# One-core language-model tower: FFN weights kept on chip, its low-rank terms as extra products, and the next sequence's token layer, queries, keys and values placed elsewhere in the attention pass

## The chip, the core and the metric

The kernel runs on one core of one Trainium2 chip. A core has a matrix engine (TensorE, PE), a vector engine (VectorE, DVE), an activation engine (ScalarE, ACT), a general engine (GpSimd, POOL) and a sync engine whose queue (SP) issues the DMA transfers. Every engine runs its own instructions in order, and they wait for each other through semaphores. The metric is the device time in microseconds (us) of one execution.

## The reference

Four sequences of 512 token numbers (vocabulary and width 256) go through a token layer, 16-head attention and a feed-forward network (FFN):

```python
# token layer: e = one_hot(idx), pos = lower-triangular Toeplitz matrix made of v
h = tril((e @ Wq.T) @ ((pos @ e) @ Wk.T).T) @ (e @ Wv.T) + 0.001
# attention, 16 heads of 16, scores / 4, softmax over all 512 tokens
h = h + out_w @ attn(layernorm(h)) + out_b
# FFN, x = layernorm(h); even/odd = the 8 even and 8 odd ones of x's tokens 1..16, counted from 0
m1 = even[:4] x odd[:4]       # 1024 x 256, an outer product per pair of tokens (4 pairs of 256 x 256)
m2 = even[4:] x odd[4:]       # as 256 x 1024
h = h + (W2 + scale * m2) @ gelu((W1 + scale * m1) @ x + b1) + b2
```

m1 and m2 are built from the sequence itself, so the FFN's effective weights differ from sequence to sequence. They have rank 4.

## The kernel before

Everything stays transposed in 128-row tiles; a "split product" keeps fp32 accuracy by writing each operand as a high part plus a low remainder (both in the fast fp32r type) and running three products: high x high, high x low, low x high (L796). So nearly every operand costs a copy on ACT (the high part) and a subtraction on DVE (the low part).

The prologue loads and splits the weights and runs sequence 0's token layer. Then one hardware loop body (L1128) runs for sequences 0 to 2 and a last, shorter copy for sequence 3. A body does attention and FFN of sequence b and the token layer of sequence b+1. The order on each engine is written out by hand. A body has these parts on PE:

1. **Lead.** 24 of the 64 score blocks (L895, 80 rows x 512) are made only to get each row's maximum (`row_max`, DVE L615). Between them stand products of the next token layer: `qg_product` (L812), `ev_product` (L829), `mix_product` (L820). `max_bank` gives them three PSUM banks in turn, so PE is at most three blocks ahead of DVE.
2. **Attention loop**, 16 steps (group g of 4 heads, key block kb). Each step makes 4 transposed score blocks (`scoresT_block`, L943), which ACT turns into `probs` by Exp (L449), and one `weigh_values` (4 value products, L956, in `x8` rows of the trace). Steps 0 to 9 also carry the other 40 score blocks. Steps 10 to 13 carry one `att_product` of the next token layer each (L796 with `hidT`, `xT`), which DVE masks and splits (`att_split`).
3. **Behind the loop.** The last group is turned and normalised (`turn_out` L967, `normalise` L663/L665), turned again (`turn(1, xn, 1)` L867), projected (`project` L1033) and added to `h`; layer norm follows, with 1/std on POOL (L345). Between them PE makes the 4 `tok_product`s (30 products of 256 columns) of the next token layer.
4. **FFN.** DMA loads W1 and W2 anew (1 MB each, into `probs`). PE spreads 8 token rows over all partitions (`broadcast`, L1067); DVE folds scale * m1 and scale * m2 into the fp32 weights (`w1_fold` L720, `w2_fold` L729); ACT makes the high parts (L479, L486), POOL and DVE the low ones (L363, L738). Then 8 `up` products (6 of 512 columns each, L796) and 8 down products (12 of 256 columns each, L1107). Gelu is L498, the split of its result L492 (ACT) and L773 (DVE).
5. Within the FFN and after it the next sequence's token rows are normalised (`tok_n`, L588) and turned; `qk_product` makes the first two query/key tiles after the sixth down product, `value_products` and the other two tiles follow the last one. SP copies queries and keys into `q_stack` and `k_stack` (L248, L253; `first_stacks` for groups 0 and 1, 12 transfers), for which score block 0 waits.

The names `pool_a` (weights, attention matrix of the token layer), `hidT`, `xT` and `probs` are reused buffers.

Of the kernel before, what the change touches and what calls it, by code (L numbers as in the profile page):

```python
# [7 lines left out]
F32 = mybir.dt.float32  # L19
# [24 lines left out]
QK_AT = (0, 1)  # L44
# [8 lines left out]
RING = 2  # L53


def tower_kernel(nc, A):
    ctx = ExitStack()
    with ctx:
# [17 lines left out]
        woT = [sb(f"woT_{c}", [P, ND, D], F32R) for c in "hl"]  # L76
        qk_bias = sb("qk_bias", [P, 4])
# [6 lines left out]
        idx_row = sb("idx_row", [P, T], I32)  # L84
        idx_col_i = sb("idx_col_i", [P, (B + 1) * NT], I32)
        idx_col = sb("idx_col", [P, (B + 1) * NT])


        onehot = sb("onehot", [P, NT, D], F32R)
        onehotT = sb("onehotT", [P, ND, T], F32R)  # L90

        pool_a = sb("pool_a", [P, 8192], F32R)
        tok = sb("tok", [P, NT, D])
        tok_n = sb("tok_n", [P, NT, D])
        qk = [sb(f"qk_{c}", [P, 4, T], F32R) for c in "hl"]
        h = sb("h", [P, NT, D])
        xn = sb("xn", [P, NT, D])
        xT = [sb(f"xT_{c}", [P, ND, T], F32R) for c in "hl"]
# [14 lines left out]
        odd_scaled = sb("odd_scaled", [P, ND, 8])  # L113
        hidT = [sb(f"hidT_{c}", [P, RING, T], F32R) for c in "hl"]

# [90 lines left out]
        def f32(ap):  # L206
            return ap.bitcast(F32)
# [11 lines left out]
        def _(sp):  # L219
# [49 lines left out]
            def sequence(b, more):  # L269
# [30 lines left out]
                if more:  # L300
                    first_stacks(seq_waits(sp, b, 1))
# [872 lines left out]
```

## Time and profile before

| | us |
|---|---|
| time before, median of 3 runs | 542.27 (542.16 to 545.23) |
| the profiled execution, its span | 542.1 |
| prologue to the first transposed score block of sequence 0 | 75.5 |
| PE, DVE, ACT, POOL busy | 471.8, 350.1, 278.0, 77.2 |
| mean granted TensorE clock | 0.928 of 2.4 GHz |

The body repeats every 122.6 us (its loop ends at 130.36, 253.11 and 375.75 us, when the last `weigh_values` ends). A busy share says little here: overlapping matmuls are counted with their latency. What is read is where PE, which runs all of this in one order, stands still, and what ends that stillness.

### The profile page before, as it was taken

How to read it: one execution, taken by the hardware profiler on the slowest of the kernel's cores; microseconds unless marked ns; L12 is line 12 of the kernel's file. 1: busy time of each engine (PE TensorE's matmuls, PEld its weight loads, DVE VectorE, ACT ScalarE, POOL GpSimd, SP SyncE). 2: the span in 40 equal slices, each digit the busy share in tenths (PEclk: the TensorE clock that was granted, in tenths of full speed). 3: DMA queues.
4: the chain of work that ended last, by engine and by line, in shares of the span. 5: the costliest groups of instructions: out<-in, count | busy, mean ns of one | idle time of the engine just before them, and what ended most of it. 6: DMA issues, size and time to landing. Idle time of an engine off the chain costs nothing.

```text
span 542.1 us, 7894 instructions
## 1 busy us (share of the span) xinstructions
PE 471.8 (87%) x2520; PEld 324.1 (60%) x2520; DVE 350.1 (65%) x697; ACT 278.0 (51%) x505; POOL 77.2 (14%) x80
## 2 busy tenths in 40 slices
PE   4837899999799799999799799999799799997696
PEld 2735664455589564555689564555689555543586
DVE  3364696752787598752787688752687696732672
ACT  2311345676475246667465247666465115686372
POOL 3830000000240010000241020000242020000250
PEclk9877688999899999999899999999899957999799
DMA  7005903104001932104001942204000940304001
GB/s 224 0 1 75 119 2 48 15 1 157 1 1 32 161 41 42 18 1 155 0 0 24 156 53 36 24 1 155 0 0 18 144 54 23 39 1 156 1 1 39
DMA packets 15411, 27.40 MB, mean 51 GB/s; under 512 B 3232, under 2 KB 7200, under 8 KB 14368
## 3 DMA queue, kind: packets, MB, share of 16 engines
q1 hardware_dynamic: 15392, 27.16, 26.3%
q8 instruction: 10, 0.16, 0.1%
q14 instruction: 9, 0.07, 0.1%
HBM read 12.21 MB, written 2.10 MB: 26 GB/s over the span
## 4 chain that ended last, share of the span: by engine, by line
PE 62%; DVE 15%; DMA 9%; SPq 4%; issue 4%; ACT 4%; DVEq 1%; POOL 0%; ACTq 0%; POOLq 0%
PE bank L943 12%; PE bank L796 12%; PE bank L895 10%; PE bank L956 9%; DMA q_stack<-qk_l 8%; PE bank L1107 7%; DVE row_max L615 3%; PE bank L867 3%; SPq L248 2%; DVE probs L729 2%; PE bank L812 2%; DVE probs L720 2%; PE bank L1033 2%; SPq L253 2%; PE bank L829 2%
## 5 line engine op out<-in xcount | busy, mean ns | idle before, releaser
L615 DVE TENSOR_REDUCE row_max<-bank 128x1 f32<-128x512 f32 x256 | 160.6, 681 | 37.0 <-PE bank L895 36.9
L449 ACT ACTIVATE probs<-bank 128x512 f32<-128x512 f32 x256 | 139.1, 600 | 69.9 <-PE bank L943 69.3
L895 PE MATMUL bank<-k_stack,q_stack 80*128 80x512 f32 x256 | 113.0, 466 | 19.3 <-DMA q_stack<-qk_l 11.5
L943 PE MATMUL bank<-q_stack,k_stack 98*128 98x512 f32 x256 | 104.9, 442 | 0.6 <-DVE xT_l L556 0.5
L943 PEld LDWEIGHTS bank<-q_stack,k_stack 98*128 98x128 f32 x256 | 48.0, 197 | 61.0 <-ACT probs L449 39.0
L895 PEld LDWEIGHTS bank<-k_stack,q_stack 80*128 80x128 f32 x256 | 53.0, 210 | 48.1 <-DVE row_max L615 25.0
L956 PE MATMUL bank<-probs,v_ext 128*32 128x512 f32 x512 | 69.9, 619 | 2.7 <-ACT probs L449 2.7
L345 POOL TENSOR_TENSOR rstd<-var_eps,minus_half 128x4 f32<-128x4 f32 (+2 forms) x12 | 13.0, 1087 | 329.8 <-DVE var_eps L582 329.8
L1107 PE MATMUL bank<-pool_a,hidT_h 128*128 128x256 f32 x256 | 47.6, 286 | 2.9 <-DVE hidT_l L773 2.8
L796 PE MATMUL bank<-xT_h,pool_a 128*128 128x512 f32 x128 | 43.3, 394 | 2.8 <-POOL pool_a L363 2.8
L1107 PEld LDWEIGHTS bank<-pool_a,hidT_h 128*128 128x128 f32 x256 | 40.4, 191 | 6.4 <-issue 4.3
L593 DVE TENSOR_TENSOR xT_l<-bank,xT_h 128x512 fp32r<-128x512 f32 x24 | 16.3, 691 | 38.6 <-ACT xT_h L407 38.6
L1107 PE MATMUL bank<-pool_a,hidT_l 128*128 128x256 f32 x128 | 36.2, 283 | 0.0
L412 ACT ACTIVATE qk_h<-bank,qk_bias 128x512 fp32r<-128x512 f32 x16 | 11.0, 688 | 45.4 <-PE bank L796 45.4
L773 DVE TENSOR_TENSOR hidT_l<-probs,hidT_h 128x512 fp32r<-128x512 f32 x32 | 26.6, 841 | 11.6 <-ACT hidT_h L492 11.6
L498 ACT ACTIVATE probs<-bank,b_col 128x512 f32<-128x512 f32 x32 | 21.9, 684 | 17.8 <-PE bank L796 16.3
L796 PEld LDWEIGHTS bank<-xT_h,pool_a 128*128 128x128 f32 x128 | 24.1, 189 | 8.0 <-issue 3.5
L363 POOL TENSOR_TENSOR pool_a<-probs,pool_a 128x512 fp32r<-128x512 f32 x16 | 23.9, 1494 | 34.8 <-ACT pool_a L479 34.8
L492 ACT ACTIVATE hidT_h<-probs 128x512 fp32r<-128x512 f32 x32 | 20.1, 629 | 14.9 <-PE bank L1107 14.9
L599 DVE SCALAR_TENSOR_TENSOR qk_l<-bank,qk_bias,qk_h 128x512 fp32r<-128x512 f32 x16 | 12.0, 751 | 22.2 <-ACT qk_h L412 22.2
L796 PE MATMUL bank<-xT_l,pool_a 128*128 128x512 f32 x64 | 25.2, 393 | 0.0
L1107 PEld LDWEIGHTS bank<-pool_a,hidT_l 128*128 128x128 f32 x128 | 24.4, 191 | 0.0
(128 smaller groups left out, 718.2 us busy)
## 6 DMA issues: line engine op xcount, KB each, us to landing
k_stack<-qk_h SPq DMA_DIRECT2D x32, 128.0 KB, 4.3
q_stack<-qk_h SPq DMA_DIRECT2D x32, 128.0 KB, 5.3
probs<-in_w1T_dram SPq DMA_DIRECT2D x4, 1024.0 KB, 4.8
probs<-in_w2T_dram SPq DMA_DIRECT2D x4, 1024.0 KB, 4.8
k_stack<-qk_l SPq DMA_DIRECT2D x16, 128.0 KB, 3.9
q_stack<-qk_l SPq DMA_DIRECT2D x16, 128.0 KB, 5.7
out_dram<-h SPq DMA_DIRECT2D x16, 128.0 KB, 6.8
idx_row<-in_idx_dram SPq DMA_DIRECT2D x5, 256.0 KB, 7.3
```

Of the source, the lines that this page charges most:

```text
L363: pool.tensor_tensor(w1_now[1][:, :, cols], w1_full[:, :, cols], f32(w1_now[0][:, :, cols]), ALU.subtract).then_inc(S["w1_l"], 1)
L449: act.activation(probs_ring[:, s % PROBS, i, :], bank[scoresT_bank(n)], ACT.Exp, scale=float(HD) ** -0.5).then_inc(S["exped"], 1)
L492: act.activation(hidT[0][:, k % RING, :], gelu[:, k % GELUS, :], ACT.Copy).then_inc(S["hid_h"], 1)
L498: act.activation(gelu[:, k % GELUS, :], bank[UP[k % 4]], ACT.Gelu, bias=b1_col[:, k:k + 1])\
L593: dve.tensor_tensor(xT[1][:, j, :], bank[TURN[n][j]], f32(xT[0][:, j, :]), ALU.subtract).then_inc(S["xT_l"], 1)
L615: dve.reduce_max(row_max[:, g % 2, at:at + 1], bank[max_bank(n)], axis=AX.X)\
L773: dve.tensor_tensor(hidT[1][:, k % RING, :], gelu[:, k % GELUS, :], f32(hidT[0][:, k % RING, :]), ALU.subtract).then_inc(S["hid_l"], 1)
L796: last = pe.matmul(out, lhs(a, k), rhs(c, k), start=(n == 0), stop=(n == len(passes) - 1))
L895: pe.matmul(bank[max_bank(n)], q_stack[0:80, g % SLOTS, at + P * i:at + P * (i + 1)], k_stack[0:80, g % SLOTS, at:at + T], start=True, sto ...
L943: pe.matmul(bank[scoresT_bank(n)], k_stack[0:STK, g % SLOTS, T * i + P * kb:T * i + P * (kb + 1)], q_stack[0:STK, g % SLOTS, T * i:T * (i ...
L956: last = pe.matmul(bank[6][VW * i:VW * (i + 1), :], v_ext[:, kb, GH * g + i, :], probs_ring[:, s % PROBS, i, :], start=(kb == 0), stop=(kb ...
L1107: last = pe.matmul(bank[SUM[i]][:, 0:D], hidT[a][:, k % RING, P * i:P * (i + 1)], w2_now[c][:, k, :], start=(k == 0 and n == 0), stop=(k = ...
```

## The change

- The split FFN weights `w1` and `w2` are made once, in the prologue, from four staging buffers (ACT makes the high parts, POOL the low ones), and stay in SBUF. The loads, folds and splits of each sequence are gone, and so are the broadcasts.
- The rank-4 terms become products. `odd` (the 4 odd tokens, scaled, in high and low part, 80 columns) times x gives `low1` (6 products of 512 columns); each `up` gets one more product of 512 columns, `even1` x `low1` (`up_low`). On the way down, W2 gets 16 more columns (272 instead of 256) that hold the odd tokens; their sums `z` are copied, turned and split into `low2`, and 4 products of 256 columns with `even2` are added to the output. `even_rows` picks the even tokens with selection matrices (2 products of 256 and 8 of 64 columns).
- The token layer of the next sequence ends inside the loop: two `att_product`s in step 10, one each in steps 11 and 12, the `tok_product`s in steps 12 and 13; DVE instead of ACT copies them out, and takes statistics there. The turn of the token rows, two of the four query/key tiles and all values stand behind the loop, ahead of the FFN. The other two tiles come after the last down product, because `qk` has half its size now.
- `scoresT_bank` has four banks instead of five from block 44 on; ACT's copy of the first turned half of the attention output moves into step 15, before its last two Exps; layer norm is done for all four blocks at once; POOL makes the next `onehot`.

On PE, in loop steps 12 and 13, before (L943 transposed scores, L796 `att_product` 2 and 3, L956 `weigh_values`, L967 `turn_out`):

```order
L943 MATMUL bank<-q_stack,k_stack 128x512 x2
L956 MATMUL bank<-probs,v_ext 32x512 x4
L943 MATMUL bank<-q_stack,k_stack 128x512 x2
L796 MATMUL bank<-hidT_h,xT_h 128x128
L796 MATMUL bank<-hidT_l,xT_h 128x128
L796 MATMUL bank<-hidT_h,xT_l 128x128
L796 MATMUL bank<-hidT_h,xT_h 128x128
L796 MATMUL bank<-hidT_l,xT_h 128x128
L796 MATMUL bank<-hidT_h,xT_l 128x128
L943 MATMUL bank<-q_stack,k_stack 128x512 x2
L967 MATMUL bank<-one_r,attT 128x128 x4
```

and in the changed kernel (L1009 transposed scores, L857 `tok_product`, L1022 `weigh_values`, L1033 `turn_out`):

```order
L1009 MATMUL bank<-q_stack,k_stack 128x512 x2
L857 MATMUL bank<-ev_pool,hot 128x256 x9
L1022 MATMUL bank<-probs,v_ext 32x512 x4
L1009 MATMUL bank<-q_stack,k_stack 128x512 x2
L857 MATMUL bank<-ev_pool,hot 128x256 x9
L1009 MATMUL bank<-q_stack,k_stack 128x512 x2
L857 MATMUL bank<-ev_pool,hot 128x256 x12
L215 REGISTER_ALU
L1033 MATMUL bank<-one_r,attT 128x128 x4
```

The 30 token products moved in; the `att_product`s stand one to three steps earlier.

On DVE, from the layer norm behind the loop to the two low parts of the FFN's input x, before (L705 the low part of the token rows, L707 the 8 odd tokens, L720 a fold of W1, L593 the low part of x):

```order
L588 TENSOR_SCALAR xn<-h,mean_var,rstd 128x256
L191 REGISTER_ALU
L705 TENSOR_TENSOR hidT_l<-xn,hidT_h 128x256
L707 TENSOR_SCALAR odd_scaled<-bank,scale 128x16
L191 REGISTER_ALU
L711 SCALAR_TENSOR_TENSOR shift<-mean_var,rstd 128x3
L714 ISA
L720 SCALAR_TENSOR_TENSOR probs<-bank,odd_scaled,probs 128x256 x2
L191 REGISTER_ALU
L593 TENSOR_TENSOR xT_l<-bank,xT_h 128x512
```

and in the changed kernel (L634 `qk_low`, L757 shift, L764 the low part of the token rows, L769 to L783 the odd tokens, L640 values, L628 the low part of x, L791 `even1`, L796 `low1`):

```order
L757 SCALAR_TENSOR_TENSOR shift<-mean_var,rstd 128x4
L611 TENSOR_SCALAR xn<-h,mean_var,rstd 128x256 x2
L634 SCALAR_TENSOR_TENSOR qk_l<-bank,qk_bias,qk_h 128x512
L764 TENSOR_TENSOR hot<-xn,hot 128x256
L769 TENSOR_SCALAR odd_h<-bank,scale 128x160
L772 SCALAR_TENSOR_TENSOR odd_l<-bank,scale,odd_h 128x80 x2
L780 TENSOR_SCALAR w_h<-bank,scale 128x4x4 x2
L215 REGISTER_ALU
L783 SCALAR_TENSOR_TENSOR w_l<-bank,scale,w_h 128x4x4
```

Behind these rows come 2 value additions and then the two `xT_l`, which before stood behind one pair of folds.

The core of the diff (`...` for what is left out):

```diff
+        w1 = [sb(f"w1_{c}", [P, ND, HID], F32R) for c in "hl"]
+        w2 = [sb(f"w2_{c}", [P, NH, WX], F32R) for c in "hl"]
...
-                wait("pv_done", STEPS - PROBS + 1)
-                sp.dma_start(w1_full, A["w1T"]).then_inc(w1_in, 16)
-                wait("pv_done", STEPS - PROBS + 2)
-                sp.dma_start(w2_full, A["w2T"]).then_inc(w2_in, 16)
                 if more:
+                    wait("pv_done", STEPS)
+                    sp.dma_start(idx_row, A["idx"][b + 2].partition_broadcast(P)).then_inc(idx_in, 16)
                     first_stacks(seq_waits(sp, b, 1))
...
+            for n, (stage, w, part) in enumerate(FFN_STAGE):
+                pool.wait_ge(ffn_h, n + 1)
+                pool.tensor_tensor(part(w[1]), staged(n), f32(part(w[0])), ALU.subtract).then_inc(ffn_l, 1)
...
+                    first_used(b + 1)
+                    qk_high(wait_next, 2)
+                wait("z_turned", 1)
+                act.activation(low2[0:LR, :], bank[LOW2][0:LR, :], ACT.Copy).then_inc(S["low2_h"], 1)
...
-                        wait("exped", n - 2 if n < WIDE + 3 else n - 4)
+                        wait("exped", n - 2 if n < WIDE + 3 else n - 3)
...
+                        if (s, i) == (ATT_STEP + 2, 3):
+                            wait_next("att_l", 3)
+                            for n in (0, 1):
+                                tok_product(wait_next, n, TOK)
...
+                def up_low(k):
+                    pe.matmul(bank[UP[k % 4]], even1[0:LR, P * k:P * (k + 1)], low1[0:LR, :],
+                              start=False, stop=True).then_inc(S["hid_sum"], 1)
...
+                pe.wait_ge(ffn_l, 4)
+                up(0)
+                even_rows()
+                low1_rows()
+                up(1)
+                wait("even1_made", 1)
+                wait("low1_l", 1)
+                up_low(0)
...
+                if more:
+                    wait("gelu_made", NH)
+                    qk_product(2)
+                wait("z_made", 1)
+                for i in range(NT):
+                    last = pe.transpose(bank[LOW2][0:LR, P * i:P * (i + 1)], z_rows[:, i, :], ident[:, :])
+                last.then_inc(S["z_turned"], 1)
+                if more:
+                    qk_product(3)
+                wait("sum_added", NT)
+                wait("low2_l", 1)
```

## Rows read from the trace of the kernel before

**Rows 1.** Busy time by stretch; columns: stretch, its length, each engine's busy us.

```profile
core 0: us, PE busy (x) PEld busy (x) DVE busy (x) ACT busy (x) POOL busy (x), PEclk, DMA share, GB/s
175.30:200.76 25.46, 20.86 (x101) 15.77 (x99) 18.87 (x35) 7.49 (x13) 2.80 (x4) 0.93 0.81 114
200.76:233.39 32.63, 31.99 (x162) 16.41 (x163) 27.48 (x49) 22.59 (x44) 0.00 (x0) 1.00 0.18 25
233.39:253.11 19.72, 19.03 (x117) 9.54 (x113) 7.00 (x17) 14.03 (x27) 0.00 (x0) 1.00 0.19 62
253.11:276.89 23.78, 18.99 (x116) 16.22 (x113) 16.20 (x43) 13.05 (x23) 5.70 (x5) 0.93 0.09 37
276.89:297.94 21.05, 21.05 (x143) 19.33 (x144) 15.79 (x31) 12.19 (x20) 6.28 (x6) 1.00 0.05 14
420.33:443.65 23.32, 18.97 (x64) 10.92 (x62) 18.07 (x34) 1.64 (x3) 2.77 (x4) 0.77 0.87 115
443.65:496.31 52.66, 50.77 (x252) 25.53 (x251) 29.52 (x52) 36.37 (x71) 0.00 (x0) 0.91 0.19 40
496.31:520.33 24.02, 16.51 (x84) 13.74 (x83) 16.09 (x43) 11.63 (x19) 5.63 (x5) 0.86 0.08 35
520.33:538.06 17.73, 17.51 (x120) 16.00 (x120) 7.42 (x9) 8.33 (x14) 5.53 (x5) 1.00 0.00 1
```

**Rows 2.** Chain of work that ended last, one body: start, us, what.

```profile
255.53 1.08 PE bank L796 x9
...
288.43 0.87 PE bank L867 x8
289.30 2.87 PE bank L1107 x24
292.17 2.81 PE bank L796 x12
298.52 5.66 DMA q_stack<-qk_l
```

**Rows 3.** DVE timeline of the lead: start, us, line, what, idle before it.

```profile
175.19 1.42 DVE L781 TENSOR_TENSOR h<-bank,h 128x256 f32<-128x256 f32 x4 [1.47 <-PE bank L1107]
...
182.10 0.69 DVE L615 TENSOR_REDUCE row_max<-bank 128x1 f32<-128x512 f32 x1 [1.27 <-PE bank L895]
184.21 0.75 DVE L599 SCALAR_TENSOR_TENSOR qk_l<-bank,qk_bias,qk_h 128x512 fp32r<-128x512 f32 x1 [1.42 <-ACT qk_h L412]
184.88 3.07 DVE L615 TENSOR_REDUCE row_max<-bank 128x1 f32<-128x512 f32 x5
```

**Rows 4.** ACT timeline at the loop's end.

```profile
249.75 2.32 ACT L449 ACTIVATE probs<-bank 128x512 f32<-128x512 f32 x4 [0.26 <-PE bank L943]
251.96 0.59 ACT L407 ACTIVATE xT_h<-bank 128x512 fp32r<-128x512 f32 x1
```

**Rows 5.** DVE timeline behind the loop.

```profile
257.71 0.69 DVE L593 TENSOR_TENSOR xT_l<-bank,xT_h 128x512 fp32r<-128x512 f32 x1 [1.43 <-ACT xT_h L407]
...
263.24 0.41 DVE L588 TENSOR_SCALAR xn<-h,mean_var,rstd 128x256 f32<-128x256 f32 x1
...
264.48 0.23 DVE L707 TENSOR_SCALAR odd_scaled<-bank,scale 128x16 f32<-128x16 f32 x1
...
283.81 3.06 DVE L588 TENSOR_SCALAR tok_n<-tok,mean_var,rstd 128x256 f32<-128x256 f32 x4 [0.90 <-POOL rstd L345]
```

**Rows 6.** POOL timeline, same stretch and the FFN.

```profile
263.37 0.99 POOL L345 TENSOR_TENSOR rstd<-var_eps,minus_half 128x3 f32<-128x3 f32 x1 [2.09 <-DVE var_eps L582]
269.06 1.28 POOL L363 TENSOR_TENSOR pool_a<-probs,pool_a 128x512 fp32r<-128x512 f32 x1 [4.70 <-ACT pool_a L479]
...
283.75 2.97 POOL L370 TENSOR_TENSOR h<-h,b_row 128x256 f32<-128x256 f32 x4
```

**Rows 7.** SP timeline, prologue: the last transfer of `first_stacks`.

```profile
52.88 0.60 SPq L253 DMA_DIRECT2D q_stack<-qk_l  x1
```

**Rows 8.** PE timeline, prologue: the first token-layer product of sequence 1.

```profile
60.81 1.05 PE L812 MATMUL bank<-onehotT,g_mat_h 128*128 128x512 f32 x2
```

More of the change, by code:

```diff
@@ L488, in hidden_high @@
+                wait("low1_sum", 1)
+                act.activation(low1[0:LR, :], bank[LOW1][0:LR, :], ACT.Copy).then_inc(S["low1_h"], 1)
                 def hidden_high(k):
@@ L860, in _, with turn @@
                 tok_product(first, i, TOK_FIRST)
[L862 removed]
+            def turn(out, src, j, done, wait_block=None):
                 for i in range(NT):
@@ L1072, in sequence @@
-                wait("rows_h", 1)
-                wait("rows_l", 1)
-                broadcast(0)
-                turn(2, xn, 0, lambda i: i and wait("rest_normed", i))
-                turn(2, xn, 1)
-                broadcast(1)
-                broadcast(2)
-                broadcast(3)
-                wait("xT_h", 3 * ND)
-                wait("xT_l", 3 * ND)
+                for j in range(ND):
+                    turn(bank[FFN_TURN[j]], xn, j, "turned",
+                         lambda i: wait("h_normed", 2) if i == 1 else i and wait("rest_normed", i - 1))
@@ new lines, in even_rows @@
+                def even_rows():
+                    wait("rows_l", 1)
+                    wait("odd2_l", ND)
+                    for part in range(2):
+                        pe.matmul(bank[EVEN][0:LR, D:2 * D], sel1[part][:, :], rows[part],
+                                  start=(part == 0), stop=(part == 1))
+                    for part in range(2):
+                        for r in range(4):
+                            last = pe.matmul(bank[EVEN][0:LR, 0:64],
+                                             sel2[part][:, SHIFTS - 4 * r:SHIFTS - 4 * r + LR], rows[part][:, r::4],
+                                             start=(part == 0 and r == 0), stop=(part == 1 and r == 3))
+                    last.then_inc(S["even_sum"], 1)
@@ new lines, in low1_rows @@
+                def low1_rows():
+                    wait("odd_l", ND)
+                    if more:
+                        wait_next("v_made", 2)
+                    for j in range(ND):
+                        for n, (a, c) in enumerate(PASSES):
+                            last = pe.matmul(bank[LOW1][0:LR, :], odd[a][:, j, :], xT[c][:, j, :],
+                                             start=(j == 0 and n == 0), stop=(j == ND - 1 and n == 2))
+                    last.then_inc(S["low1_sum"], 1)
```

725 lines of the change are left out of this document (400 added, 325 removed).

## The prediction

> **What bounds the kernel now.** I first cut one body of the hardware loop (122.65 us, loop end 130.36 to loop end 253.11) into stretches with the view of busy time by stretch [rows 1]. The reader is to compare PE's column with the length. Lead (175.30 to 200.76): 25.46 us, PE 20.86, DVE 18.87. Attention steps 0 to 9: 32.63, PE 31.99. Steps 10 to 15: 19.72, PE 19.03 while DVE has 7.00 and ACT 14.03. Behind the loop up to the first down product: 23.78, PE 18.99. Down products: 21.05, PE 21.05, no gap. So PE sets the loop and the down stage, and there is slack only in the lead and behind the loop. Then the chain of waits and the timelines say what ends PE's gaps. In the lead score block 0 waits for the stacks, whose last transfer is issued at 298.52 and takes 5.66 us [rows 2]; after the first row maximum (182.10) DVE does nothing for 1.42 us, then a `qk_low` of 0.75, and goes on with maxima at 184.88 [rows 3]. Behind the loop it is the alternation of ACT, DVE and PE in turns, norm and splits.
>
> Prices: 12 products of 512 columns take 2.81 us, so 0.234 each; 24 of 256 columns 2.87, so 0.12 each, as the 9 token products in 1.08; 8 turns 0.87 [rows 2]. A DVE pass over 512 columns from PSUM is 0.69, over 16 columns 0.23, over 256 columns of `xn` 0.41 [rows 5]; a maximum about 0.61 (5 in 3.07) [rows 3]; an Exp about 0.58 (4 in 2.32), an ACT copy 0.59 [rows 4].
>
> **The change, part by part.**
>
> *Loop, steps 10 to 15.* 30 token products come in, 30 x 0.12 = 3.6 us. The stretch has 0.69 us of PE gap [rows 1], and that gap is PE's wait for the last Exps, which stays. ACT's copy of the turned half (0.59) stood behind the last Exp [rows 4] and now stands before the last two, on which the last value products wait: +0.5. The switches between kinds add about 0.2. The DVE side fits: behind the last token product come copy-out 0.69, 2 statistics, aggregation and 0.7 of `normalise`, about 2.9 us, while PE turns, weighs and makes 4 blocks for 2.9. Sum **+4.3** (bounds: 0.5 if all products hide, 5.5 if DVE is 1 us late).
>
> *Behind the loop.* Out: 30 token products (3.6), 16 broadcast products (1.9), DVE's folds. In: turn of the token rows 0.87, two query/key tiles 2.8, values 24 x 0.12 = 2.9, `low1` 6 x 0.234 = 1.4, four `up_low` 0.94, `even_rows` 2 x 0.12 + 8 small at about 0.1 = 1.0. PE's work rises by 4.4 us. I walk it from the loop's end (0). `attT`, turn, `normalise`, token turns and ACT's and DVE's three 0.6 to 0.7 splits give the attention output's low part at 5.6 (before 258.40 - 253.11 = 5.3 [rows 5]). Tile 0 stands in front of the second projection, so that ends at 7.9. Four additions and four statistics in a row, aggregation: 10.4; POOL's 1/std for four blocks, 0.99 for three [rows 6], I take 1.3: 11.7. Normalised rows and turns end at 13.5, high parts at 14.5. PE meanwhile makes tile 1 and the values until 12.2, so it hardly stands still. Then DVE has, in order, `qk_low` 0.75, the token rows 0.42, seven small operations at 0.15 to 0.3 (the nearest row is 0.23) 1.6, two values 0.8, and only then the two low parts of x, 1.4: done at 17.8. PE waits for them from 15.6. `even_rows`, `low1`, `up(1)`, the split of `low1` (ACT 0.6, DVE 0.7) and `up_low(0)`: 22.1. `up(2)`, `up_low(1)`, second Gelu, high part, low part: first down product at **26.1**, before 23.8: **+2.3** (bounds 0, if the small operations hide, and 4).
>
> *Down stage.* Out: token turn 0.87 and two query/key tiles 2.81 [rows 2]. In: four `up_low` 0.94, 16 columns on 96 products, 96 x 0.12 x 16/256 = 0.7, waits at the end where nothing stands between the last four down products 0.2. **-1.9**.
>
> *Lead.* Out: values 2.9, the wait for the stacks (groups 0 and 1 are sent during the FFN now), the `qk_low` and gap behind the first maximum. In, all on DVE in one chain: four `z` copies 0.8, four additions 1.42 [rows 3], `onehotT` 0.9, `qk_low` 0.7, `low2` 0.7, `qk_low` 0.7, output 1.4: the first maximum starts at 6.7 behind the last down product; before 182.10 - 175.30 = 6.8. No gain there; the folded weights' freedom is spent on `low2`. From then on maxima run without the 184.21 + 0.67 - 182.71 = 2.2 us of hole, and less is left to PE: **-2.9** (bounds -1.5, -4). The last lead (23.32 [rows 1]) has only maxima: -2.5.
>
> *Prologue.* Loads (2 MB more), ACT's high parts and POOL's low parts (1.28 us per 128x512 [rows 6], some 9 us) lie beside the first token layer. New on the path: ACT may copy tile 2 only when the stacks of group 1 have landed, 52.88 + 5.6 = 58.5 [rows 7, 2], then 2 copies and a low part: score block 1 at 61, the first token-layer product at 62.7 instead of 60.81 [rows 8]. **+2.0** (0 to 5).
>
> *Last sequence.* Loop +0.5, behind it +0.4 (no token work on either side: 24.0 to 24.4), down stage 17.73 + 0.94 + 0.7 + 0.1 = +1.8. Behind the last down product the copies, turn, `low2` and output now follow each other: 4.0 us (542.1 - 538.06) become 7.6. Sum **+6.3**.
>
> *Sum*: 3 x (4.3 + 2.3 - 1.9) = 14.1; leads -2 x 2.9 - 2.5 = -8.3; prologue 2.0; last 6.3: **+14.1** on the span of 542.1, 556.2. The span stands 0.2 under the median of 542.27: **556**.
>
> **A rule weighed.** The change takes POOL's work out of the FFN. While POOL added the bias (2.97 us), DVE's four `tok_n` took 3.06, 0.77 each, against 0.41 for the same form beside POOL's small operation [rows 5, 6]. The Trainium skill, page "SBUF — State Buffer", section "Who interferes with whom", has the two engines share one port pair as an exclusive lock, in which the loser waits for the other's whole instruction; these rows agree. By the slowdown seen, the prologue's four token norms cost 3.1 us as before. Were each pair held for a whole POOL subtraction (2.6 us for 1024 columns, 3.8 for 1536, from 1.28 per 512), they would take 6.4, and the time would be 559. That rival has 5 in 100, inside the forecast's range.
>
> **The rivals.**
> A, *the token products hide in the loop*. If steps 10 to 15 were set by ACT, as 14.03 of 19.72 busy might suggest, the 3 x 4.3 us vanish: 556 - 13 = **543**, not slower. It decides where PE's gap per step exceeds what is put in; against it is the gap of 0.69 [rows 1]. 12 in 100.
> B, *the low-rank terms hide*. If DVE's small operations are short enough and POOL quick, the first down product comes at 23.8: 556 - 3 x 2.3 = **549**. For it: PE had 4.8 us of gap there [rows 1]. 15 in 100.
> C, *A and B together*: **536**. 7 in 100.
> D, *the clock falls*. PE stands still for most of the time before the first maxima. In the last sequence, where the lead kept PE at 0.77 of 2.4 GHz, that is, at 1.2 part of the time, the loop behind it took 52.66 us at 0.91 though it has 3.9 us less work than the 52.35 at 1.00 [rows 1]: 4.2 us lost. If each loop lost this, 556 + 3 x 4.2 = **569**. Against it: the lead has idled before too, at 0.93, and steps 0 to 9 were at 1.00. The Trainium skill, "TensorE: Matmul & The Clock Gate", Part 1, says that the slow level is the default and activity lifts it; by that rule the fuller stretch behind the loop stays at 2.4 GHz, as I priced it. 8 in 100.
> The forecast itself (550 to 562) has 58 in 100.
>
> **The numbers.** 541 to 564 takes in the forecast, A and B and leaves C and D out. About 1% (5.4 us) is what can be told from no change. Faster by over 1%, under 536.8: C, 0.08. Within 1%, up to 547.7: A and part of B, 0.19. Slower: 0.73.
>
> **What would show each step.** Steps 10 to 15 at 24 us and still without PE gaps; DVE's low parts of x ending 17.8 us behind the loop's end, first down product at 26; the down stage 19.1; first maximum 6.7 behind the last down product and the first transposed score block at 22.6 (before 25.46); 7.6 us from the last down product to the end. The body would repeat every 124.4 us instead of 122.65. Wrong it would be above all if steps 10 to 15 stay near 20 us, or if the granted clock in steps 0 to 9 falls below 1.00.

## The result and the profile after

| | before | after |
|---|---|---|
| median, same chip | 543.59 us (542.16 to 545.23, 4 runs) | 559.22 us (559.03 to 560.99, 4 runs) |
| ratio to before, 95% interval | | 1.0313 (1.0271 to 1.0356) |
| profiled execution, span | 542.1 | 559.2 |
| PE, DVE, ACT busy | 471.8, 350.1, 278.0 | 487.9, 338.9, 260.8 |
| mean granted TensorE clock | 0.928 | 0.923 |

The change makes the kernel 3.1% slower. (The ratio agrees with the median of 542.27 us that stands ahead of the prediction; over the 543.59 of this table alone it would be 1.029.) I predicted 556 with a range of 541 to 564.

First the busy time by stretch of the changed kernel (columns as in [rows 1]): lead of sequence 1, its attention steps 0 to 9, its steps 10 to 15, behind its loop up to the first down product, its down stage, the next lead; then behind sequence 0's loop; then sequence 0's loop; then the last lead, the last loop, what is behind it, and the end.

```profile
185.98:209.91 23.93, 20.65 (x86) 15.10 (x85) 20.92 (x40) 7.98 (x14) 7.41 (x9) 0.86 0.30 56
209.91:242.37 32.46, 32.01 (x162) 16.41 (x163) 27.50 (x49) 22.61 (x44) 0.00 (x0) 1.00 0.18 25
242.37:266.17 23.80, 22.76 (x148) 13.64 (x144) 12.07 (x33) 13.70 (x27) 1.43 (x2) 1.00 0.00 1
266.17:291.62 25.45, 22.11 (x131) 17.52 (x131) 16.24 (x45) 10.47 (x18) 3.31 (x4) 1.00 0.54 72
291.62:310.51 18.89, 18.87 (x124) 17.43 (x125) 4.85 (x7) 9.37 (x15) 0.00 (x0) 1.00 0.00 0
310.51:333.43 22.92, 19.53 (x87) 14.12 (x86) 20.84 (x40) 7.98 (x14) 7.40 (x9) 0.93 0.31 58
140.33:167.00 26.67, 23.44 (x131) 18.62 (x131) 16.24 (x45) 10.46 (x18) 3.31 (x4) 0.94 0.48 70
81.52:140.33 58.81, 57.29 (x306) 31.85 (x306) 39.89 (x81) 36.36 (x71) 1.41 (x2) 0.94 0.10 15
...
435.44:455.72 20.28, 17.50 (x47) 9.25 (x45) 19.87 (x39) 2.13 (x4) 7.38 (x9) 0.67 0.36 66
455.72:508.55 52.83, 51.08 (x253) 25.86 (x252) 29.65 (x52) 36.23 (x71) 0.00 (x0) 0.90 0.11 17
508.55:532.26 23.71, 17.51 (x87) 13.39 (x87) 12.01 (x33) 8.22 (x14) 4.00 (x5) 0.86 0.00 0
551.36:559.20 7.84, 1.35 (x9) 0.91 (x8) 3.98 (x11) 0.59 (x1) 0.00 (x0) 0.72 0.20 67
```

Beside [rows 1] the reader is to see four things. Steps 10 to 15 take 23.80 us instead of 19.72, and PE is busy for 22.76 of them instead of 19.03. The down stage takes 18.89 and the lead behind it 22.92, where [rows 1] have 21.05 and 25.46. The border between the two isn't the same mark in all these rows, though: 297.94 and 175.30 lie 0.10 and 0.22 us behind the end of the last down product, 310.51 and 185.98 lie 0.17 and 0.10 ahead of it. By that end in both traces the down stage takes 19.06 instead of 20.95, and the leads 23.83 and 22.75 instead of 25.68 and 25.60. And the same 131 products behind the loop take 25.45 us at a clock of 1.00 and 26.67 at 0.94. The last column but two is worth as much attention as the lengths.

The ledger of the 17.1 us on the span, by differences of marks read in both traces (start of the first transposed score block, end of the loop, start of the first down product and end of the last one):

| term | predicted | measured |
|---|---|---|
| prologue, up to sequence 0's first transposed block (75.46, now 81.52) | +2.0 | +6.1 |
| three loops | +12.9 | +11.7 (3 x 3.9) |
| three stretches behind a loop | +6.9 | +7.5 (2.9, 1.7, 2.9) |
| three down stages | -5.7 | -5.6 |
| three leads | -8.3 | -7.6 (1.9, 2.9, 2.9) |
| last sequence from its loop on | +6.3 | +5.0 |
| sum | +14.1 | +17.1 |

The prologue, from the timelines of the changed kernel (start, us, engine, line, tiles, in brackets the wait before it and who ended it):

```profile
23.28 0.30 DVE L581 TENSOR_TENSOR bank<-bank,causal 128x128 f32<-128x128 f32 x1 [1.81 <-PE bank L857]
...
34.03 5.45 DVE L611 TENSOR_SCALAR probs<-tok,mean_var,rstd 128x256 f32<-128x256 f32 x4
...
34.65 2.34 POOL L363 TENSOR_TENSOR w_l<-h,w_h 128x1024 fp32r<-128x1024 f32 x1
36.95 2.39 POOL L363 TENSOR_TENSOR w_l<-xn,w_h 128x1024 fp32r<-128x1024 f32 x1
...
39.63 1.94 PE L933 MATMUL bank<-one_r,probs 128*128 128x128 f32 x8 [9.26 <-DVE probs L611]
...
56.60 0.79 PE L962 MATMUL bank<-k_stack,q_stack 80*128 80x512 f32 x1 [3.42 <-DMA q_stack<-qk_l]
64.96 2.38 PE L962 MATMUL bank<-k_stack,q_stack 80*128 80x512 f32 x4 [7.57 <-DVE qk_l L634]
67.13 1.05 PE L873 MATMUL bank<-hot,g_mat_h 128*128 128x512 f32 x2
...
54.89 0.60 SPq L263 DMA_DIRECT2D q_stack<-qk_l  x1
...
62.78 1.27 ACT L429 ACTIVATE qk_h<-bank,qk_bias 128x512 fp32r<-128x512 f32 x2 [14.47 <-DMA q_stack<-qk_l]
```

DVE's four token norms take 5.45 us, where they took 3.00 (start 34.36) in the kernel before, and they end with POOL's second weight subtraction. The last stack transfer of group 1 is issued 2.0 us later than in [rows 7] and lands only at 62.7, after 7.8 us instead of the 5.6 that I had taken. ACT waits 14.47 us for it. In the kernel before the same transfer (issued at 52.88) landed just as late, 7.9 us after its issue, but no copy of ACT waited for it there. The view of that one transfer in the kernel before:

```profile
DMA to landing us min/median/max: 7.9/7.9/7.9
```

### The profile page after: what moved, and what is told of

Same layout as the page of the kernel before. It is cut to its first block, busy times and chain, and to the rows that moved or that the text cites. A ratio compares the mean times of both kernels' runs of the same rounds, so it can differ in the third digit from the quotient of the medians.

```text
span 559.2 us, 7922 instructions
## 1 busy us (share of the span) xinstructions
PE 487.9 (87%) x2584; PEld 333.9 (60%) x2584; DVE 338.9 (61%) x708; ACT 260.8 (47%) x473; POOL 72.8 (13%) x86
## 4 chain that ended last, share of the span: by engine, by line
PE 64%; DVE 16%; DMA 6%; ACT 4%; SPq 4%; issue 4%; POOL 1%; DVEq 1%; ACTq 0%
PE bank L1009 10%; PE bank L962 10%; PE bank L1213 9%; PE bank L1022 8%; PE bank L1185 7%; PE bank L857 6%; DMA q_stack<-qk_l 5%; DVE row_max L650 3%; PE bank L873 2%; SPq L258 2%; PE bank L933 1%; ACT probs L476 1%; SPq L263 1%; PE bank L891 1%; PE bank L1167 1%
## 5 line engine op out<-in xcount | busy, mean ns | idle before, releaser
L1009 PE MATMUL bank<-q_stack,k_stack 98*128 98x512 f32 x256 | 103.4, 441 | 0.6 <-DVE tokT_l L574 0.5
L1009 PEld LDWEIGHTS bank<-q_stack,k_stack 98*128 98x128 f32 x256 | 48.1, 197 | 61.5 <-ACT probs L476 31.4
L1022 PE MATMUL bank<-probs,v_ext 128*32 128x512 f32 x512 | 69.9, 619 | 3.3 <-ACT probs L476 3.3
L814 DVE TENSOR_TENSOR hot<-probs,hot 128x512 fp32r<-128x512 f32 x32 | 22.2, 693 | 59.5 <-ACT hot L514 59.5
L1213 PE MATMUL bank<-w_h,hot 128*128 128x272 f32 x256 | 52.8, 291 | 1.1 <-DVE hot L814 1.0
L1213 PEld LDWEIGHTS bank<-w_h,hot 128*128 128x128 f32 x256 | 41.8, 188 | 4.2 <-issue 3.5
L1213 PE MATMUL bank<-w_l,hot 128*128 128x272 f32 x128 | 36.9, 288 | 0.0
L514 ACT ACTIVATE hot<-probs 128x512 fp32r<-128x512 f32 x32 | 20.1, 629 | 18.4 <-PE bank L1213 18.4
L429 ACT ACTIVATE qk_h<-bank,qk_bias 128x512 fp32r<-128x512 f32 x16 | 10.9, 689 | 36.9 <-PE bank L857 22.4
L1185 PE MATMUL bank<-xT_l,w_h 128*128 128x512 f32 x64 | 21.6, 411 | 4.4 <-DVE xT_l L628 4.1
L386 POOL TENSOR_TENSOR h<-h,b_row 128x256 f32<-128x256 f32 x16 | 12.1, 776 | 97.2 <-PE bank L1213 91.3
L1213 PEld LDWEIGHTS bank<-w_l,hot 128*128 128x128 f32 x128 | 24.1, 189 | 0.7
L1185 PE MATMUL bank<-xT_h,w_h 128*128 128x512 f32 x64 | 22.7, 430 | 1.0 <-ACT xT_h L424 1.0
L1022 PEld LDWEIGHTS bank<-probs,v_ext 128*32 128x32 f32 x512 | 10.2, 109 | 21.8 <-ACT probs L476 10.8
L1185 PE MATMUL bank<-xT_h,w_l 128*128 128x512 f32 x64 | 21.1, 412 | 0.0
L634 DVE SCALAR_TENSOR_TENSOR qk_l<-bank,qk_bias,qk_h 128x512 fp32r<-128x512 f32 x16 | 11.8, 744 | 14.0 <-ACT qk_h L429 13.9
```

The costliest lines, as they stand in the source:

```text
L386: pool.tensor_tensor(h[:, i, :], h[:, i, :], b2_row[:, :], ALU.add)\
L514: act.activation(hidT[0][:, k % RING, :], gelu[:, k % GELUS, :], ACT.Copy).then_inc(S["hid_h"], 1)
L814: dve.tensor_tensor(hidT[1][:, k % RING, :], gelu[:, k % GELUS, :], f32(hidT[0][:, k % RING, :]), ALU.subtract).then_inc(S["hid_l"], 1)
L1009: pe.matmul(bank[scoresT_bank(n)], k_stack[0:STK, g % SLOTS, T * i + P * kb:T * i + P * (kb + 1)], q_stack[0:STK, g % SLOTS, T * i:T * (i ...
L1022: last = pe.matmul(bank[6][VW * i:VW * (i + 1), :], v_ext[:, kb, GH * g + i, :], probs_ring[:, s % PROBS, i, :], start=(kb == 0), stop=(kb ...
L1185: pe.matmul(bank[UP[k % 4]], w1[a][:, j, P * k:P * (k + 1)], xT[c][:, j, :], start=(n == 0 and j == 0), stop=False)
```

## The experiments

Each run's ratio is to executions of the kernel before that were taken beside it (medians 541.43, 542.44 and 542.11 us). The intervals are 0.3 to 0.6% wide on either side, so the stages of the trace carry the small differences. Two things vary between executions of the same code: how late the first weights land (the row at 23.28 above starts up to 2.8 us later in other runs), and in which bodies the granted clock falls.

### One token product per tile in the loop

```
                if more and s >= ATT_STEP: ...
-    last = split_product(bank[...], att..., ev..., i + 1)
+    last = pe.matmul(out, att[0][:, tri[i]:tri[i] + P], ev[:, i, 0, :], start=True, stop=True)
```

> Leaves out part of the computation: inside the attention loop 4 token products of 128x256 are made instead of 30 (one per output tile), so the token rows are wrong. Theory 'TensorE sets the loop': 26 products of 0.12 us go, 3.1 us in each of three loops; the stretch from the first transposed score block to the loop's end is 53.1 instead of 56.26, and the time 549.8. Rival A of the prediction 'they hide': the stretch stays at 56.2 and the time at 559.

Measured: 552.96 us, ratio 1.0201 (1.0163 to 1.0238). Busy time by stretch, two loops:

```profile
206.76:260.01 53.25, 51.56 (x280) 26.93 (x280) 39.45 (x81) 36.29 (x71) 1.42 (x2) 1.00 0.11 16
329.50:382.69 53.19, 51.53 (x280) 26.93 (x280) 39.45 (x81) 36.29 (x71) 1.42 (x2) 1.00 0.11 16
```

The loop falls from 56.26 to 53.2, 3.0 us for 26 products, so PE sets it and rival A is dead. The total fell by only 1.1 points, some 6 us of the 9.4: in this run all three stretches behind a loop took 26.7 us, and one lead more was slow (23.7 at a clock of 0.86).

### POOL's weight subtractions after the norms

```
             for n, (stage, w, part) in enumerate(FFN_STAGE):   # POOL, prologue
+            first("tok_normed", NT)   (ahead of the loop)
                 pool.wait_ge(ffn_h, n + 1)
```

> Edit: in the prologue POOL starts its four subtractions (low parts of the FFN weights) only when DVE's four token norms are done. Theory 'shared port pair': the norms took 5.45 us beside the subtractions against 3.0 beside nothing but small work, because DVE waits for whole POOL instructions. Then they take about 3.1 or less, the first turn of the token rows starts at 37.4 us instead of 39.63, everything behind it comes 2.2 us earlier, and the time is 557.0. Rival 'the lock only moves': the subtractions now lie beside the low parts and the value additions of DVE, which are stretched instead, and the time stays at 559. Rival 'other cause' (the norms are slow by their form): the turn stays at 39.6.

Measured: 556.23 us, ratio 1.0261 (1.0228 to 1.0294). Timeline of its prologue:

```profile
24.61 0.30 DVE L582 TENSOR_TENSOR bank<-bank,causal 128x128 f32<-128x128 f32 x1 [1.81 <-PE bank L858]
...
35.36 1.54 DVE L612 TENSOR_SCALAR probs<-tok,mean_var,rstd 128x256 f32<-128x256 f32 x4
...
36.98 2.35 POOL L364 TENSOR_TENSOR w_l<-h,w_h 128x1024 fp32r<-128x1024 f32 x1 [0.85 <-DVE probs L612]
...
37.04 1.94 PE L934 MATMUL bank<-one_r,probs 128*128 128x128 f32 x8 [5.34 <-DVE probs L612]
```

The four norms take 1.54 us, about half of the 3.00 in the kernel before, where POOL's bias additions lay beside them. The turn starts at 37.04, although this execution's token layer ran 1.33 us later: 3.9 us are won at this point, where 2.2 were expected. The subtractions then lie beside DVE's two low parts of the token rows, which read PSUM and still take 0.69 each. So it was the pairing of these two kinds of work, norms from SBUF to SBUF and POOL's subtractions, and not every DVE instruction pays for it. The Trainium skill, page "SBUF — State Buffer", section "Who interferes with whom", says that of DVE and POOL whoever issues first gets the shared pair for the whole instruction; the norms' end with the second subtraction agrees.

### Early maxima in the prologue

```
-        for n in (2, 3): qk_low(first, n)          # DVE
         for n in range(EARLY): max_of(first, n)
+        for n in (2, 3): qk_low(first, n, QK_FIRST)
+        QK_FIRST = (3, 4, 3, 2)                    # fourth tile in bank 2, not 5
-                if n == 1: first("qk_l", 4)        # PE, ahead of score block 1
```

> Edit: in the prologue the fourth query/key tile goes to PSUM bank 2 instead of bank 5, and DVE makes the first five row maxima ahead of the low parts of tiles 2 and 3, so that score blocks 1 to 4 no longer wait for the stacks of group 1. Theory 'two query/key buffers': the 8.4 us between score block 0 (56.6) and score block 1 (64.96) are the wait for the last stack transfer of group 1 (landing 62.7), because ACT may overwrite the two tiles only then. Then block 1 follows block 0 at about 57.4, five maxima (3.1 us) are made inside the wait, the first transposed score block comes at 78.4 instead of 81.52, and the time is 556.1. Rival 'the lead is bound by its own chain': token products and low parts are late by as much, the first transposed block stays at 81.5 and the time at 559.

Measured: 558.5 us, ratio 1.0326 (1.0284 to 1.0368). Timeline:

```profile
57.72 0.96 PE L963 MATMUL bank<-k_stack,q_stack 80*128 80x512 f32 x3 [2.93 <-DMA q_stack<-qk_l]
...
58.25 3.08 DVE L651 TENSOR_REDUCE row_max<-bank 128x1 f32<-128x512 f32 x5 [2.41 <-PE bank L963]
...
63.85 1.26 ACT L430 ACTIVATE qk_h<-bank,qk_bias 128x512 fp32r<-128x512 f32 x2 [13.93 <-DMA q_stack<-qk_l]
...
80.14 0.50 PE L1008 MATMUL bank<-q_stack,k_stack 98*128 98x512 f32 x1 [0.17 <-DVE tokT_l L575]
```

From score block 0 to the first transposed block it takes 22.4 us instead of 24.9: the wait for the stacks was on the path, worth 2.5 us of the 3.1 expected. The median doesn't show it; a change of 2.5 us is inside the two intervals. The time of this run alone is inconclusive.

### The low parts of x first

```
                 dve.tensor_tensor(rows[1], ...)
+                for j in range(ND):
+                    turned_low(wait, 1, j)
                 ... seven small operations, two values
-                for j in range(ND):
-                    turned_low(wait, 1, j)
```

> Edit: behind the loop DVE makes the two low parts of the turned FFN input right behind the low part of the token rows, ahead of its seven small operations and two value additions. Theory 'DVE's order behind the loop': TensorE's wait of 1.36 us in front of the last third of the first up product goes, a wait of about 0.3 for the small operations stays, the stretch from the loop's end to the first down product falls from 25.45 to 24.3 in four sequences, and the time is 554.8. Rival 'the next chain is as late': the even rows and the first low-rank sum come later by what the low parts come earlier, and the time stays at 559.

Measured: 554.24 us, ratio 1.0246 (1.0204 to 1.0289). One row of its timeline, then busy time behind sequence 1's loop:

```profile
279.30 0.31 PE L1151 MATMUL bank<-hot,sel_h 128*80 128x256 f32 x1 [0.91 <-DVE w_l L785]
```

```profile
262.85:287.39 24.54, 21.76 (x130) 17.45 (x131) 16.22 (x45) 10.46 (x18) 3.30 (x4) 1.00 0.55 75
```

The wait of 1.36 us for `xT_l` is gone and one of 0.91 for the small operations stands in its place: 24.54 instead of 25.45, 0.9 of the 1.15 expected, in the three bodies. The last sequence gained nothing (23.69, in the changed kernel 23.71). In this run the clock stayed at 1.00 behind all three loops, and sequence 0's loop took 56.2 us instead of 58.8. So the time came near the expected 554.8 partly by luck: the order accounts for 2.7 us (3 x 0.9) of the 3.6 in the ratios.

### Without the low-rank terms, and before without its folds

The first leaves all low-rank work (the extra products and the small operations that feed them) out of the changed kernel, the second all broadcast products and folds out of the kernel before:

```
 after.py                                     before.py
-  even_rows(); low1_rows()                   -  broadcast(0); ... broadcast(3)
-  up_low(k)                                  -  w1_fold(0); ... w2_fold(1); ... w1_fold(3)
-  z_rows, low2, LOW_SUM, W2 at 256 columns   -  wait("w1_made", 4); wait("w2_made", ND)
```

> Leaves out part of the computation: the changed kernel without its low-rank terms (no even rows, no first low-rank sum, no extra product per block of the first layer, W2 256 columns wide, no second low-rank sum), so the output lacks the tokens' own weight changes. Theory 'they are on TensorE's path': behind the loop 1.0 + 1.4 + 0.94 us of products and the 1.4 us wait for the low parts go (25.45 to 20.8), the down stage loses 0.94 + 0.7 (18.9 to 17.3), the lead its turn, split and sum (2.0), the end 3.6: 4 x 4.6 + 4 x 1.6 + 3 x 2.0 + 3.6 = 34, time 524 to 528. Rival B of the prediction 'hidden': behind the loop at most 1 us goes, time 548 to 552.

Measured: 522.2 us, ratio 0.9625 (0.9580 to 0.9670). Busy time behind a loop, in the down stage and at the end:

```profile
255.18:274.77 19.59, 18.07 (x109) 15.16 (x109) 11.81 (x34) 10.31 (x17) 3.12 (x4) 1.00 0.44 65
274.77:292.22 17.45, 17.34 (x122) 16.11 (x121) 4.84 (x7) 8.72 (x14) 0.00 (x0) 1.00 0.29 32
...
514.10:518.20 4.10, 0.00 (x0) 0.00 (x0) 1.42 (x4) 0.00 (x0) 0.00 (x0) 1.00 0.38 128
```

Behind the loop 19.59 instead of 25.45, down stage 17.45 instead of 19.06, the end 4.10 instead of 7.84. From 1.0313 to 0.9625 of 542.1 us are 37 us: that is what the low-rank terms cost in this form, their products, small operations and waits together. A few us of it are clock (two of the changed kernel's stretches behind a loop took 1.2 us more at 0.94, here none did). All the rest of the change together, its dearer prologue included, lies 20 us under the kernel before.

> Leaves out part of the computation: the kernel before without its folds (no 16 broadcast products, no DVE folds; the weights are still loaded and split in every sequence), so the output lacks the same terms. It prices what the change took away. Theory 'the folds were mostly hidden': 1.9 us of products and two DVE folds (0.9) ahead of the low parts of x lay on the path, 2.5 to 3 us per sequence behind the loop (23.78 to 21), time 530 to 532 beside a before of 541.4. Rival 'the folds set the FFN's start': DVE's 16 folds of some 0.45 held the first down product, 5 to 6 us per sequence, time 518 to 521.

Measured: 552.32 us, ratio 1.0199 (1.0140 to 1.0259). Work was taken out and the kernel became 10 us slower; both theories missed. Busy time in a lead, a loop and behind it, then one row of the timeline:

```profile
172.80:200.26 27.46, 22.66 (x102) 17.18 (x101) 18.96 (x35) 7.49 (x13) 2.81 (x4) 0.88 0.73 106
200.26:252.64 52.38, 51.07 (x275) 25.87 (x275) 34.53 (x65) 36.66 (x71) 0.00 (x0) 1.00 0.18 40
252.64:277.90 25.26, 18.57 (x97) 15.39 (x97) 10.01 (x27) 13.05 (x23) 5.88 (x5) 0.80 0.08 34
```

```profile
269.91 0.77 PE L790 MATMUL bank<-xT_h,pool_a 128*128 128x512 f32 x1 [2.64 <-POOL pool_a L363]
```

With 16 products less PE stands still for 2.64 us (0.60 in the kernel before) until POOL's split is there, and the products behind it run at 1.2 GHz: a single one takes 0.77 instead of 0.47. So I put the broadcasts alone back.

> Leaves out part of the computation as the run of before without its folds does, but with the 16 broadcast products (1.9 us of TensorE) put back; nobody reads them, and DVE's folds stay out. In the run without folds the stretch behind the loop took 25.0 to 25.3 us instead of 23.7, with the granted clock at 0.79, though work had gone. Theory 'the clock': without the broadcasts TensorE stands still long enough that it is granted 1.2 GHz for the first products of the FFN and of the lead. With them back the stretch is 23.5 or less at a clock of 0.93 or more, the lead 25.6 instead of 27.5, and the time 536 to 542. Rival 'the split chain': the weights' splits on ScalarE and POOL, now starting at another point, are what is late; then the broadcasts change nothing and the time stays at 552.

Measured: 541.64 us, ratio 0.9995 (0.9965 to 1.0026). Busy time in a lead and behind the next loop:

```profile
172.66:198.64 25.98, 21.12 (x101) 16.01 (x101) 18.96 (x35) 7.50 (x13) 2.80 (x4) 0.93 0.78 112
...
251.05:274.77 23.72, 18.98 (x113) 16.14 (x113) 10.23 (x27) 13.09 (x24) 5.90 (x5) 0.93 0.08 35
```

16 products per sequence that nobody reads win 10.7 us, and PE's wait for POOL's split is back at 0.68 us. Two things follow. What runs behind the wait depends on what PE did ahead of it: with the broadcasts the clock of the stretch is 0.93 instead of 0.80. And all 16 DVE folds of a sequence together cost the kernel before nothing that shows: with them it takes the same time, within 0.3%. The Trainium skill, "TensorE: Matmul & The Clock Gate", Part 1, has the slow level as the default and activity lift it; this pair of runs agrees.

### Tokens behind the loop, and the best order

```
 # PE behind the loop                          # PE in the FFN
-  project(0, 2); project(0, 3); turn_tok      -  up(0); even_rows(); low1_rows(); up(1)
+  ... tok_product 0, 1; turn; tok_product     +  up(0); up(1); even_rows(); low1_rows(); up(2)
+  2, 3; project(1, i); turn_tok
```

The right side, with the prologue's two edits and DVE's order, is the first of these two; the left side comes on top in the second (DVE's copy-out, statistics and norms move with it).

> The edits of the runs on late subtractions, early maxima and DVE's order together, and on TensorE the second up product ahead of the even rows and the first low-rank sum (the third behind them). Theory: with DVE's new order TensorE waited 0.91 us for the small operations; the second up product covers this, and the chain to the first Gelu is no longer: behind the loop 23.3 instead of 24.55 with DVE's order alone and 25.45 in the changed kernel. With 3.1 and 2.5 us of the prologue: 558.4 - 5.6 - 4 x 2.1 = 544.4. Rival 'the split of the first low-rank sum is the chain': the first low-rank sum comes 1.4 us later behind the second up product and takes the gain; behind the loop 24.5, time 549.

> The previous kernel with the token products, their copy-out, statistics and norms taken out of the attention loop and put behind it, between the projection's halves. Theory 'TensorE sets the loop, but waits behind it': the stretch from the first transposed score block to the loop's end falls from 56.2 to 52.8; behind the loop 3.5 us of products come in of which the waits of 1.1 + 0.3 + 0.8 us swallow some, and DVE gets 4.4 us more: behind the loop 23.3 to 25.8, net -1 in three sequences, time 541.5. Rival 'DVE's chain sets the stretch behind the loop': all 4.4 us of DVE's token work delay the residual additions and the norm; behind the loop 27.7 or more, time 547 or more.

Measured: 545.92 us, ratio 1.0069 (1.0037 to 1.0100), and 565.68 us, ratio 1.0426 (1.0378 to 1.0474). Busy time behind the loop of the first; then a loop and the stretch behind it of the second, and two rows of that one's timeline:

```profile
256.40:280.20 23.80, 21.85 (x133) 17.46 (x131) 16.23 (x45) 10.10 (x18) 3.31 (x4) 1.00 0.55 75
```

```profile
203.76:256.78 53.02, 51.16 (x276) 26.26 (x276) 34.54 (x65) 36.31 (x71) 0.00 (x0) 1.00 0.11 16
256.78:290.48 33.70, 27.57 (x162) 22.81 (x161) 21.24 (x61) 10.11 (x18) 4.73 (x6) 0.90 0.40 54
```

```profile
267.68 1.09 PE L936 MATMUL bank<-one_r,probs 128*128 128x128 f32 x8 [3.25 <-DVE probs L613]
270.88 0.79 PE L860 MATMUL bank<-tokT_h,wqkvT_h 128*128 128x512 f32 x1 [2.11 <-DVE tokT_l L625]
```

The two prologue edits and the order take 2.4 of the 3.1 points back; I had expected 23.3 behind the loop and got 23.8. The loop gives its 3.2 us back when the token products leave it, as expected, but the stretch behind grows by 9.9 instead of 2.5: PE waits 3.25 and 2.11 us for DVE's norms and low parts, then runs at 1.2 GHz for some 5 us (granted clock 0.50 from 270.9 to 275.0). The rival, that DVE's chain sets this stretch (27.7 us or more), is the one that held, and it too was short by 6. In this arrangement the loop is the better place for them; another one (the norms later, inside the FFN, as before) wasn't tried.

### Work that nobody needs

First, two useful products moved into PE's wait in the lead:

```
                 qk_product(3)
+                wait("sum_added", 2)
+                seq_waits(pe, b, 2)("hotT_made", ND)
+                qg_product(0, 0); qg_product(0, 1)
```

> The kernel with both prologue edits and the new order, and two of the next token layer's products of the lead moved ahead, into TensorE's wait of 1.28 us behind the last query/key tile (in the prologue ahead of score block 3). Theory 'the clock': TensorE holds 2.4 GHz through the lead, which falls from 23.85 to 22.8 us in two bodies and by some tenths in the last; time 543.5 beside the 545.9 without it. Rival 'DVE sets the lead': its maxima follow each other at 0.61 us whatever the clock; the lead stays at 23.8, time 546.

Measured: 546.49 us, ratio 1.0087 (1.0055 to 1.0119). A lead of the kernel without this edit; then two leads and a loop with it:

```profile
176.31:200.16 23.85, 20.57 (x87) 15.02 (x85) 20.92 (x40) 7.97 (x14) 7.39 (x9) 0.86 0.30 56
```

```profile
175.82:198.63 22.81, 20.55 (x86) 14.87 (x85) 20.73 (x40) 7.76 (x14) 7.42 (x9) 0.85 0.32 59
297.76:321.00 23.24, 20.78 (x86) 15.10 (x85) 20.81 (x40) 7.76 (x14) 7.39 (x9) 0.85 0.31 58
321.00:379.67 58.67, 57.15 (x306) 31.81 (x306) 39.92 (x81) 36.32 (x71) 1.42 (x2) 0.94 0.10 14
```

PE's wait of 1.28 us is down to 0.27 and the leads are 0.6 to 1.0 us shorter, but the clock in them stays at 0.85, and behind the second one the loop runs at 0.94 and loses 2.4 us. No gain; the theory that this keeps 2.4 GHz fell.

Then dummies in the last sequence, once in that kernel and once in the kernel before:

```
+    def fill(count, to):
+        for _ in range(count): pe.matmul(bank[to], woT[0][:, 0, 0:P], g_mat[0]..., start=True, stop=True)
 else:                                  # last lead
-    more_scores(MG + 1 - EARLY)
+    for _ in range(MG + 1 - EARLY): more_scores(1); fill(1, 3)
     ...
+    fill(14, 6)                        # behind project(1, i); 6 in the kernel before
```

> The previous kernel with dummy products on TensorE in the last sequence alone: one of 512 columns (0.23 us at 2.4 GHz) behind each row-maximum block of its lead, 14 behind its projection; they are written to a free PSUM bank and read by nobody. Theory 'the clock': the last lead runs at 0.67 of 2.4 GHz for want of work, the loop behind it at 0.90, the stretch behind that at 0.86; with the dummies the loop falls from 52.9 to 49, the stretch behind from 24.0 to 22, time 6 us under the previous kernel. Rival 'added work is only added': the lead gets longer by up to 19 x 0.23 = 4.4 us and the rest stays, time up to 4 us over it.

> The kernel before with the same dummy products in its last sequence: one behind each row-maximum block of the last lead and 6 behind its projection. It tells whether what the dummies give back belongs to the change. Theory 'the clock, in either kernel': the last loop falls from 52.7 to 49 and the time from 542.4 to 537.5. Rival 'only the changed kernel has the slack for it': no change, 542.

Measured: 541.71 us, ratio 1.0011 (0.9983 to 1.0039), and 538.93 us, ratio 0.9959 (0.9932 to 0.9986). Last lead, last loop and what is behind it, first in the one and then in the other:

```profile
422.16:442.67 20.51, 18.48 (x70) 11.94 (x68) 20.08 (x39) 2.12 (x4) 7.39 (x9) 0.92 0.35 65
442.67:491.37 48.70, 46.94 (x253) 22.77 (x252) 28.89 (x52) 35.62 (x71) 0.00 (x0) 1.00 0.12 18
491.37:513.61 22.24, 18.51 (x100) 14.09 (x101) 12.01 (x33) 8.32 (x15) 4.04 (x5) 1.00 0.00 0
```

```profile
416.22:439.56 23.34, 19.07 (x81) 13.17 (x79) 18.34 (x34) 1.64 (x3) 2.80 (x4) 0.93 0.86 113
439.56:488.36 48.80, 46.91 (x252) 22.62 (x251) 28.76 (x52) 35.82 (x71) 0.00 (x0) 1.00 0.20 43
```

The last loop takes 48.7 us at 1.00 instead of 52.8 at 0.90, for a lead that is 0.2 us longer. The kernel before gains 3.9 us there, the changed one 4.1, so this isn't the change's. The changed kernel with all edits only draws level with the kernel before; the fastest kernel that does the whole computation is the kernel before with the dummies, 0.4% under it.

## Why the prediction was right and where it was wrong

**The side and the size.** The forecast of 556 lay 0.6% under 559.2, and the main reason held: the change puts more on PE's path than it takes off. Part of the closeness is luck: the terms missed by +4.1 (prologue), -1.2 (loops), +0.6 (behind them), +0.1 (down), +0.7 (leads) and -1.3 (last sequence), and so partly cancel. The body was to repeat every 124.4 us; it did so after 125.8 and 123.5 (loop ends 140.33, 266.17 and 389.68). How much of it the low-rank terms are, my sum never said, since it was made by stretch; the run without them says 37 us, against 20 won by the rest.

**Steps 10 to 15, +4.3 expected.** +4.1 (23.80), and PE's gaps are 1.0 us, 0.84 of it the wait for the last Exps (0.69 before), so the products went on top and hid nowhere. The run with 4 token products instead of 30 gives 3.0 us for 26, so 3.5 for all; the rest of the loop's 3.9 is 0.4, room for the 0.7 that I gave to the early half copy and the switches, which I didn't test apart. Rival A (12 in 100) is out, and C with it.

**Behind the loop, +2.3.** +1.7 at the full clock: 25.45 for a walk that gave 26.1, `xT_l` at 17.0 for 17.8, and PE's wait in front of it, 1.36 us, where I put it. But two of three bodies took 2.9. The step that failed is the sentence that the fuller stretch "stays at 2.4 GHz, as I priced it": twice it did not (0.94), 1.2 us each. Rival B is out too: without the low-rank work the stretch takes 19.59, so it doesn't hide there.

**Down stage, -1.9.** -1.9 in each of three (19.06 for 20.95).

**Lead, -2.9.** By the end of the last down product -2.9 at a clock of 0.92 (22.75 for 25.60) and -1.9 at 0.86 (23.83 for 25.68); the fall of the clock wasn't in the term. The first maximum starts 6.3 us behind that end in both, and 7.0 in the kernel before: a little more than the gain of 0.1 that I had. The low-rank chain there costs what I said it would: PE waits 1.28 us for `low2`.

**Prologue, +2.0: the term that was mis-sized, +6.1.** I took DVE's norms at 3.1 us and gave the held port pair 5 in 100; they took 5.45, and the run with POOL's subtractions behind them showed the cause. That this rival named 559, and 559.2 came, is luck: it had 6.4 us for the norms, and it had no part in the other half of the miss. The turn came 2.2 us later for it (39.63 instead of 37.42). Another 2.2 us are the stack transfer: I took its landing time from a row of another stage with 5.6 us, and it had 7.8. This was a misreading and no effect of the change, since the trace of the kernel before has 7.9 for the very transfer of [rows 7]. It is the last of 12 issued some 0.6 us apart, and in the changed kernel the first landed 3.4 us after its issue, the sixth 5.5, the ninth 6.8 and the twelfth 7.8. That the step "ACT may copy tile 2 only when the stacks of group 1 have landed" is what sets score block 1 was right, and early maxima take 2.5 us of it back.

**Last sequence, +6.3.** +5.0: the end 7.84 as expected (7.6), the down stage +1.5 of 1.8, the loop +0.2 of 0.5, and behind the loop -0.3 instead of +0.4.

**Rival D, the clock falls in steps 0 to 9.** Not in the loops of sequences 1 and 2 (1.00). In sequence 0's loop it was 0.94 before and after. It does happen elsewhere in other runs: with POOL's late subtractions the loop of sequence 1 took 58.75 us at 0.94, 2.5 more than at 1.00 and not 4.2. (The 4.2 of the last loop, too, is 3.9 by the dummies in the kernel before.) That the clock matters was right; I looked for it in the wrong stretch.

## What to carry to other kernels

Ask of work that is to be taken away whether it was on the path at all: here DVE's 16 folds per sequence cost nothing that could be measured, and what replaced them cost 37 us, most of it on the engine that bounds everything. Where DVE works from SBUF to SBUF beside long POOL instructions, as the norms here, price it by the length of those POOL instructions, not by the slowdown seen elsewhere. Read a transfer's landing time from the row of that very transfer: the last of a row of issues lands later than the first. Where PE stands still for a few us, price what comes behind it at 1.2 GHz too, and try filling the wait.

## What the runs showed of the hardware

- Adding PE work can win time: 16 unread products per sequence win 10.7 us in the kernel before without its folds (552.3 to 541.6), and 25 or 33 unread products of 512 columns in the last sequence 3 us in the kernel before and 5 in the changed one.
- The same instructions with the same waits ran at different clocks in different bodies of one execution (behind the loop 25.45 at 1.00, 26.67 at 0.94; loops of 56.2 and 58.7). Behind the loop PE's waits were 1.14, 0.34 and 1.36 us in all three bodies. What decides between them stays open: filling 1.0 us of the lead's wait did not settle it.
- Four DVE norms of 256 columns took 1.54 us with no POOL addition or subtraction beside them, 3.00 beside four POOL additions of 256 columns (2.91 us), 5.45 beside POOL subtractions of 1024 columns (2.34 and 2.39). DVE's low parts of 512 columns, which read PSUM, took 0.69 beside such subtractions as elsewhere.
- POOL pays in the same way: its 1/std for two blocks took 0.72 us beside DVE's copy out of PSUM and 2.27 beside DVE's subtraction of 1536 columns from SBUF (1.75).
- Twelve transfers of 128 KB within SBUF, issued some 0.6 us apart: the first landed 3.4 us after its issue, the sixth 5.5, the twelfth 7.8 (7.9 in the kernel before).
